# Four-block transformer on one core: loads of returned rows one step earlier, and keys and values of the sigmoid attention four blocks ahead

## The chip, the core and the metric

The kernel runs on one core of a Trainium2 chip. The metric is device time in microseconds of one execution; lower is better. Before the change the median of three runs is 1732.98 us (1728.78 to 1743.31).

## The reference

x has 128 sequences of 64 tokens with 128 features, 8192 tokens in all; the context has the same shape. Eight residual blocks follow each other: four attentions over the context, and a feed-forward part after each. The two attentions that the change touches are these (cut):

```python
    def _layernorm(x, axis=-1, eps=1e-05): ...            # no scale, no shift
    def _L1_xattn_ref(q, k, v, Wq, bq, Wk, bk, Wv, bv):   # QK_DIM = 32
        qp = jnp.einsum('bsd,ed->bse', q, Wq) + bq
        kp = jnp.einsum('bsd,ed->bse', k, Wk) + bk
        vp = jnp.einsum('bsd,ed->bse', v, Wv) + bv
        z = jax.nn.sigmoid(jnp.einsum('bqe,bke->bqk', qp, kp) / scale)
        return jnp.einsum('bqk,bkd->bqd', z, vp)
    ...
    x = x + _L0_ffn_ref(_layernorm(x), ...)               # experts: two rows return per token
    x = x + _L1_xattn_ref(_layernorm(x), ctx_1024, ctx_1024, ...)
    ...
    x = x + _L2_ffn_ref(_layernorm(x), ...)               # one expert: one row returns per token
    x = x + _L3_xattn_ref(_layernorm(x), mask, ctx_1024, ctx_1024, ...)   # softmax attention
    x = x + _L3_ffn_ref(_layernorm(x), ...)               # best of 16: scale and bias by token
    return x
```

## The kernel before

x stays in SBUF (`res.x`, `x_sb`) through all phases. The tokens are cut into NB = 16 blocks of 512 tokens, a block being four tiles of 128 tokens. The phases a, f/i, b, h, c/j and d run one after the other with a barrier between them; in each, the five engines run programs of their own that are written out by hand, and semaphores order them. `run_steps` calls a function `step(s, q, h)` for each step s, with q = s mod 4; a step works on several blocks at different stages, and the order of the lines in `step` is the order on that engine. `after(engine, semaphore, n)` waits until the semaphore has reached n and does nothing for n of 0 or less.

The feed-forward experts write their results, sorted by expert, to DRAM (`routed0.back` two rows per token, `routed2.back` one). The attention phase after them reads them back in the order of the tokens. `Returned` (L1544) holds a ring of four blocks, `y`; its `load(engine, i, q)` (L1557) issues one DMA of 256 KB per choice, two in phase b and one in phase d, after the block three earlier has been added.

Phase b (`phase_sigmoid_attention`, L782) is the sigmoid attention. The sync engine (SP) issues for block i the returned rows and then the block of the transposed context, `ctxT`, which has two slots: its `load` waits until the values of block i-2 are through TensorE (`v_ps`). VectorE (DVE) in step s adds the returned rows of block s+3 to x (L913, L918), takes its statistics, adds the attention of block s to x (`residual`, L928) and copies the values of block s+1 out of PSUM (`values`, L923). GpSimd (POOL) makes the reciprocal deviations (L340). TensorE (PE) in step s makes the keys (L824), queries (L835) and values (L829) of block s+1, the attention of block s (`attend`, L852), transposes block s+2 (`turn`, L818) and makes the scores of block s+1 (L843). ScalarE (ACT) makes the sigmoids of block s (L874), the key of block s+1 (L879), the normalised block s+2 (L356), the query (L884) and copies the transposed block (L889). `kT` has one slot and `val` two. `SelectedBias.values` (ACT) and `.low` (DVE, L2642) at the start of phase b prepare a constant of phase h.

Phase d (`phase_masked_attention_and_affine`, L948) runs the last attention and the last expert step together, five blocks deep. VectorE in step s adds the returned rows of block s+3 (`add_returned`, L1206), works on the routing of block s-3, ends with the result of block s-4 (`finish`, L1282). TensorE in step s begins with `turn_prob` (L1046) and `expert` (L1088), then queries (L1028), `attend` (L1054), `turn_back` (L1061), `turn_front` (L1022), offsets (L1033), `hidden` (L1067), `pick` (L1080), scores (L1038) and `route` (L1073). The sync engine's step s before the change is

```python
                if 1 <= s and s + 3 < NB:
                    returned.load(sp, s + 3, (q + 3) % 4)
                if s + 2 < NB:
                    load_transposed(s + 2, q % 2)
                if s + 1 < NB:
                    load(s + 1, (q + 1) % 2)
                if 4 <= s:
                    store(s - 4, q % 2)
```

`load_transposed` (L981) waits for the scores of two blocks earlier, `load` (L986) for the attention of two blocks earlier, and `store` (L990) for VectorE's result of block s-4.

Of the kernel before, what the change touches and what calls it, by code (L numbers as in the profile page):

```python
# [14 lines left out]
ACT = mybir.ActivationFunctionType  # L15
# [8 lines left out]
P = 128  # L24
D = 128
# [3 lines left out]
TB = 4  # L29
BLK = TB * P  # L30
# [751 lines left out]
def phase_sigmoid_attention(nc, res, sem, bias):  # L782
    ph = Phase(nc, "b")
    w, col = res.w_qkv1, res.cols
    ln, returned = JointNorm(nc, ph, sem, res, None), Returned(nc, ph, sem, res, res.routed0)
    xhat, ctxT = ph.sb("xhat", [P, 2, TB, D]), ph.sb("ctxT", [P, 2, BLK])
    xT, qT, kT = (ph.sb(n, [P, BLK]) for n in ("xT", "qT", "kT"))
    val, sig = ph.sb("val", [P, 2, TB, D]), ph.sb("sig", [P, BLK])
    bank_t, bank_q, bank_k, bank_v, bank_s0, bank_s1, bank_o = (ph.ps(f"bank{i}") for i in range(7))
    bank_s = [bank_s0, bank_s1]  # L790
    ctx_in = [sem(f"b_ctx_in{p}") for p in range(2)]
# [5 lines left out]
    with nc.Block() as block:  # L797
        @block.sync
        def _(sp):
            def load(i, p):  # L800
                after(sp, v_ps, i - 1)
                sp.dma_start(ctxT[:, p, :], res.ctxT_dram[:, bass.ds(i * BLK, BLK)]).then_inc(ctx_in[p], 16)

            for i in range(NB):
                returned.load(sp, i, i % 4)
                load(i, i % 2)

        @block.gpsimd
        def _(pool):
# [2 lines left out]
        @block.tensor  # L812
        def _(pe):
            def turn(i, p):
                pe.wait_ge(ln.front_done, i + 1)
                after(pe, xT_done, i)
                for t in range(TB):
                    op = pe.transpose(bank_t[:, bass.ts(t, P)], xhat[:, p, t, :], res.ident[:, :])  # L818
                op.then_inc(xT_ps, 1)

            def keys(i, p, half):
                pe.wait_ge(ctx_in[p], 16 * (half + 1))
                after(pe, k_done, i)
                pe.matmul(bank_k[:, :], w[:, 1, :], ctxT[:, p, :], start=True, stop=True).then_inc(k_ps, 1)  # L824

            def values(i, p):
                after(pe, v_done, i)
                for t in range(TB):
                    op = pe.matmul(bank_v[:, bass.ts(t, P)], ctxT[:, p, bass.ts(t, P)], w[:, 2, :], start=True, stop=True)  # L829
                op.then_inc(v_ps, 1)  # L830

            def queries(i):
                pe.wait_ge(xT_done, i + 1)
                after(pe, q_done, i)
                pe.matmul(bank_q[:, :], w[:, 0, :], xT[:, :], start=True, stop=True).then_inc(q_ps, 1)  # L835

            def scores(i, p):
                after(pe, sig_done, i - 1)
                pe.matmul(bank_s[p][:, :], res.batch_rows_b[:, :], res.batch_off_b[:, :], start=True, stop=True)
                pe.wait_ge(k_done, i + 1)  # L840
                pe.wait_ge(q_done, i + 1)
                for t in range(TB):
                    op = pe.matmul(bank_s[p][:, bass.ts(t, P)], kT[:, bass.ts(t, P)], qT[:, bass.ts(t, P)],  # L843
                                   start=False, stop=True, skip_group_check=True)
                op.then_inc(score_ps, 1)

            def attend(i, p):
                pe.wait_ge(sig_done, i + 1)
                pe.wait_ge(v_done, i + 1)
                after(pe, x_done, i)  # L850
                for t in range(TB):
                    op = pe.matmul(bank_o[:, bass.ts(t, P)], sig[:, bass.ts(t, P)], val[:, p, t, :], start=True, stop=True)  # L852
                op.then_inc(att_ps, 1)

            def step(s, q, h):
                if 0 <= s + 1 < NB:
                    keys(s + 1, (q + 1) % 2, (s + 1) // 2)
                    queries(s + 1)
                    values(s + 1, (q + 1) % 2)
                if 0 <= s:  # L860
                    attend(s, q % 2)
                if 0 <= s + 2 < NB:
                    turn(s + 2, q % 2)
                if 0 <= s + 1 < NB:
                    scores(s + 1, (q + 1) % 2)

            run_steps(step, -2, NB)

        @block.scalar
        def _(act):  # L870
            def sigmoids(i, p):
                act.wait_ge(score_ps, i + 1)
                after(act, att_ps, i)
                act.activation(sig[:, :], bank_s[p][:, :], ACT.Sigmoid, scale=scale).then_inc(sig_done, 1)  # L874

            def key(i):
                act.wait_ge(k_ps, i + 1)
                after(act, score_ps, i)
                act.activation(kT[:, :], bank_k[:, :], ACT.Identity, bias=col[:, 8:9]).then_inc(k_done, 1)  # L879

            def query(i):
                act.wait_ge(q_ps, i + 1)
                after(act, score_ps, i)
                act.activation(qT[:, :], bank_q[:, :], ACT.Identity, bias=col[:, 7:8]).then_inc(q_done, 1)  # L884

            def turned(i):
                act.wait_ge(xT_ps, i + 1)
                after(act, q_ps, i)
                act.activation(xT[:, :], bank_t[:, :], ACT.Copy).then_inc(xT_done, 1)  # L889

            def step(s, q, h):
                if 0 <= s:
                    sigmoids(s, q % 2)
                if 0 <= s + 1 < NB:
                    key(s + 1)
                if 0 <= s + 2 < NB:
                    ln.normalise(act, s, s + 2, 0, xhat[:, q % 2, :, :], xT_ps, s + 1)
                if 0 <= s + 1 < NB:
                    query(s + 1)
                if 0 <= s + 2 < NB:  # L900
                    turned(s + 2)

            bias.values(act)
            run_steps(step, -2, NB)

        @block.vector
        def _(dve):
# [11 lines left out]

            def values(i, p):  # L920
                dve.wait_ge(v_ps, i + 1)
                after(dve, att_ps, i - 1)
# [7 lines left out]
            def step(s, q, h):  # L930
# [17 lines left out]
def phase_masked_attention_and_affine(nc, res, sem):  # L948
# [27 lines left out]
    with nc.Block() as block:  # L976
        @block.sync
        def _(sp):
# [2293 lines left out]
```

## Time and profile before

| | us |
|---|---|
| median of three runs | 1732.98 |
| lowest and highest run | 1728.78, 1743.31 |
| the profiled execution | 1745.75 |
| its span, first to last instruction | 1743.7 |
| TensorE busy | 1392.5 (80%) |
| VectorE busy | 1179.0 (68%) |
| ScalarE busy | 915.8 (53%) |
| GpSimd busy | 819.7 (47%) |

The busy shares are means over phases with different limits; the two phases of the change are 835 to 940 us (b) and 1513 to 1744 us (d). The timelines give the start of a group of instructions in us from the span's start, its length, the engine, the line, the operation, output and inputs, how many, and in brackets how long the engine had stood idle before and what ended that. SPq is the sync engine's queue of DMA issues; its rows show when a DMA was issued, not when it landed. PEclk is the granted TensorE clock as a share of 2.4 GHz; it has two levels, 1.2 and 2.4 GHz, and a value between them is a mean over a stretch. A row of the windows gives a stretch and its length, then the busy us (and instructions) of PE, PEld, DVE, ACT and POOL, PEclk, the busy share of the DMA engines and GB/s.

### The profile page before, as it was taken

How to read it: one execution, taken by the hardware profiler on the slowest of the kernel's cores; microseconds unless marked ns; L12 is line 12 of the kernel's file. 1: busy time of each engine (PE TensorE's matmuls, PEld its weight loads, DVE VectorE, ACT ScalarE, POOL GpSimd, SP SyncE). 2: the span in 40 equal slices, each digit the busy share in tenths (PEclk: the TensorE clock that was granted, in tenths of full speed). 3: DMA queues.
4: the chain of work that ended last, by engine and by line, in shares of the span. 5: the costliest groups of instructions: out<-in, count | busy, mean ns of one | idle time of the engine just before them, and what ended most of it. 6: DMA issues, size and time to landing. Idle time of an engine off the chain costs nothing. (4 is left out here: it accounts for less than half of the span.)

```text
span 1743.7 us, 35971 instructions
## 1 busy us (share of the span) xinstructions
PE 1392.5 (80%) x9246; PEld 1153.2 (66%) x9247; DVE 1179.0 (68%) x4220; ACT 915.8 (53%) x2305; POOL 819.7 (47%) x983
## 2 busy tenths in 40 slices
PE   3999979989699999999596555556877488488996
PEld 3878858778599999999374233335766466355664
DVE  3888867787555555555575788885897455457666
ACT  2677643333144444434574788885774133276664
POOL 1222216667434444444222999973777466421111
PEclk9999979999899999999798566656886699788768
DMA  6111001111411111111441000004232222222221
GB/s 235 43 42 42 24 1 44 43 40 45 117 46 54 53 53 52 54 49 49 118 144 33 1 1 0 0 0 146 84 89 60 63 73 74 76 79 80 73 74 43
DMA packets 95274, 104.52 MB, mean 60 GB/s; under 512 B 12756, under 2 KB 70758, under 8 KB 94280
## 3 DMA queue, kind: packets, MB, share of 16 engines
q1 hardware_dynamic: 78512, 67.66, 13.4%
q0 software_dynamic: 12928, 26.67, 4.6%
q10 hardware_dynamic: 3736, 9.07, 1.4%
q8 instruction: 39, 0.64, 0.2%
q14 instruction: 59, 0.48, 0.1%
HBM read 69.73 MB, written 33.62 MB: 59 GB/s over the span
## 5 line engine op out<-in xcount | busy, mean ns | idle before, releaser
L2001 POOL DMA_INDIRECT routed_back<-i_result,i_dest x140 | 136.5, 975 | 209.1 <-ACT i_result L2105 185.7
L2140 DVE TENSOR_TENSOR norm_rows<-norm_rows,i_bank_u 128x512 f32<-128x512 f32 x140 | 96.2, 687 | 152.4 <-ACT norm_rows L2096 152.4
L1482 POOL DMA_INDIRECT routed_rows_in<-norm_rows,f_row_slot x128 | 127.5, 996 | 68.0 <-issue 68.0
L2096 ACT ACTIVATE norm_rows<-i_bank_g 128x512 f32<-128x512 f32 x140 | 83.6, 597 | 115.5 <-PE i_bank_u L2052 115.5
L2065 PE MATMUL i_bank_y<-down_sb,norm_rows 128*128 x1120 | 138.1, 277 | 0.0
L2065 PEld LDWEIGHTS i_bank_y<-down_sb,norm_rows 128*128 128x128 f32 x1120 | 131.8, 193 | 0.2
L2052 PE MATMUL i_bank_g<-i_x_hi,i_mine 128*128 128x256 f32 x560 | 114.1, 296 | 2.5 <-DVE i_x_lo L2128 2.5
L340 POOL TENSOR_TENSOR d_ln_rstd<-d_ln_var,minus_half 128x8 f32<-128x8 f32 (+1 forms) x20 | 28.6, 1430 | 178.3 <-DVE d_ln_var L332 174.5
L2052 PE MATMUL i_bank_u<-i_x_hi,i_mine 128*128 128x256 f32 x560 | 107.1, 284 | 0.0
L1732 ACT ACTIVATE f_silu<-f_bank_g 128x512 f32<-128x512 f32 x64 | 38.2, 597 | 126.8 <-PE f_bank_u L1669 121.7
L1903 POOL DMA_INDIRECT routed_back<-j_result,j_dest x72 | 70.4, 978 | 46.0 <-issue 19.3
L2105 ACT ACTIVATE i_result<-i_bank_y,i_dest 128x128 f32<-128x128 f32 x140 | 43.9, 364 | 91.0 <-PE i_bank_y L2065 91.0
L2135 DVE CAST i_mine<-f_parts 128x2048 fp32r x70 | 85.7, 1225 | 7.7 <-PEq L1626 7.3
L2052 PEld LDWEIGHTS i_bank_g<-i_x_hi,i_mine 128*128 128x128 f32 x560 | 86.9, 192 | 3.4 <-DVE i_x_lo L2128 3.1
L122 POOL TENSOR_TENSOR a_ln_rstd<-a_ln_var,minus_half 128x4 f32<-128x4 f32 x16 | 16.1, 1009 | 154.9 <-DVE a_ln_var L116 154.9
L2052 PEld LDWEIGHTS i_bank_u<-i_x_hi,i_mine 128*128 128x128 f32 x560 | 87.5, 192 | 0.0
L2806 PE MATMUL h_bank_h<-h_ident,h_u 128*128 128x128 f16 x256 | 32.2, 304 | 62.0 <-ACT h_u L2861 58.6
L2052 PE MATMUL i_bank_u<-i_x_lo,i_mine 128*128 128x256 f32 x280 | 79.4, 284 | 0.0
L2052 PE MATMUL i_bank_g<-i_x_lo,i_mine 128*128 128x256 f32 x280 | 79.4, 283 | 0.0
L1679 PE MATMUL f_bank_y<-down_sb,f_hid 128*128 128x128 f32 x512 | 72.1, 285 | 7.7 <-DVE f_hid L1815 7.5
L1679 PEld LDWEIGHTS f_bank_y<-down_sb,f_hid 128*128 128x128 f32 x512 | 64.6, 193 | 17.6 <-DVE f_hid L1815 15.1
L1482 POOL DMA_INDIRECT routed_rows_in<-norm_rows,c_row_slot x64 | 63.2, 987 | 22.5 <-issue 22.2
(412 smaller groups left out, 4557.8 us busy)
## 6 DMA issues: line engine op xcount, KB each, us to landing
i_rows<-routed_rows_in SPq DMA_DIRECT2D x70, 130.0 KB, 2.2
b_returned_y<-routed_back SPq DMA_DIRECT2D x32, 256.0 KB, 3.6
j_rows<-routed_rows_in SPq DMA_DIRECT2D x72, 64.5 KB
x_sb<-in_x SPq DMA_DIRECT2D x16, 256.0 KB, 2.8
a_ctxT<-in_ctxT SPq DMA_DIRECT2D x16, 256.0 KB, 2.7
b_ctxT<-in_ctxT SPq DMA_DIRECT2D x16, 256.0 KB
c_ctxT<-in_ctxT SPq DMA_DIRECT2D x16, 256.0 KB, 3.3
c_ctx<-in_ctx SPq DMA_DIRECT2D x16, 256.0 KB, 2.9
```

The costliest lines, as they stand in the source:

```text
L1482: pool.indirect_dma_start(out=self.r.rows_in, out_offset=bass.IndirectOffsetOnAxis(ap=index, axis=0), in_=rows[:, c, p, t, :], in_offset=N ...
L1679: op = pe.matmul(bank_y[:, bass.ts(t, P)], hid[:, c % 2, bass.ts(t, P)], down[:, SH, c, :], start=(c == 0 and t == 0), stop=(c == CH - 1), ...
L1732: act.activation(silu[:, c % 2, :], bank_g[c % 2][:, :], ACT.Silu).then_inc(silu_done, 1)
L1903: pool.indirect_dma_start(out=self.r.back, out_offset=bass.IndirectOffsetOnAxis(ap=self.dest[:, e:e + 1], axis=0), in_=self.result[:, q, : ...
L2001: pool.indirect_dma_start(out=routed.back, out_offset=bass.IndirectOffsetOnAxis(ap=dest[:, q, a, 0:1], axis=0), in_=result[:, q % 2, a, :] ...
L2052: op = pe.matmul(bank[k][:, bass.ts(a, WIDE)], mine[:, p, w, bass.ts(c, P)], x[:, p, :], start=(term == 0), stop=(term == 2))
L2065: op = pe.matmul(bank_y[p][:, bass.ts(a, D)], hid[:, p, c // 2, c % 2, bass.ts(a, P)], down[:, bass.ds(e, 1), c, :].rearrange("p a d -> p ...
L2096: act.activation(silu[:, k, :, :], bank_g[k][:, :].rearrange("p (a n) -> p a n", a=2), ACT.Silu).then_inc(silu_done, 1)
L2105: op = act.activation(result[:, p, a, :], bank_y[p][:, bass.ts(a, D)], ACT.Copy, scale=share[:, q, a, 1:2])
L2135: dve.tensor_copy(mine[:, p, :, :], parts[:, bass.ds(e, 1), :, :].rearrange("p e k n -> p (e k) n")).then_inc(mine_done, 1)
L2140: dve.tensor_tensor(hid[:, p, k, :, :], silu[:, k, :, :], bank_u[k][:, :].rearrange("p (a n) -> p a n", a=2), ALU.mult)\
L2806: op = pe.transpose(bank_h[k][:, t, c, :], low_half(u[:, p, 2 * k + t, bass.ts(c, P)]), ident16[:, :])
```

## The change

In phase d the sync engine loads the returned rows of block s+4 in step s, from step 0 on, where it loaded those of block s+3 from step 1 on. In phase b the rings of `ctxT`, `kT` and `val` have four slots each. The keys and values of blocks 0 and 1 are made ahead of the steps, and step s makes those of block s+4. The sync engine loads the context one block further ahead, and waits there for the values of block i-4 instead of i-2. The operation `bias.low` moves on VectorE from the phase's start to the end of step NB-3.

```diff
-    xhat, ctxT = ph.sb("xhat", [P, 2, TB, D]), ph.sb("ctxT", [P, 2, BLK])
-    xT, qT, kT = (ph.sb(n, [P, BLK]) for n in ("xT", "qT", "kT"))
-    val, sig = ph.sb("val", [P, 2, TB, D]), ph.sb("sig", [P, BLK])
+    xhat, ctxT = ph.sb("xhat", [P, 2, TB, D]), ph.sb("ctxT", [P, 4, BLK])
+    xT, qT, kT = ph.sb("xT", [P, BLK]), ph.sb("qT", [P, BLK]), ph.sb("kT", [P, 4, BLK])
+    val, sig = ph.sb("val", [P, 4, TB, D]), ph.sb("sig", [P, BLK])
...
             def load(i, p):
-                after(sp, v_ps, i - 1)
+                after(sp, v_ps, i - 3)
                 sp.dma_start(ctxT[:, p, :], res.ctxT_dram[:, bass.ds(i * BLK, BLK)]).then_inc(ctx_in[p], 16)
 
-            for i in range(NB):
+            returned.load(sp, 0, 0)
+            load(0, 0)
+            load(1, 1)
+            for i in range(1, NB):
                 returned.load(sp, i, i % 4)
-                load(i, i % 2)
+                if i + 1 < NB:
+                    load(i + 1, (i + 1) % 4)
...
             def step(s, q, h):
+                if s + 4 < NB:
+                    keys(s + 4, q)
                 if 0 <= s + 1 < NB:
-                    keys(s + 1, (q + 1) % 2, (s + 1) // 2)
                     queries(s + 1)
-                    values(s + 1, (q + 1) % 2)
+                if s + 4 < NB:
+                    values(s + 4, q)
                 if 0 <= s:
-                    attend(s, q % 2)
+                    attend(s, q)
...
-                    scores(s + 1, (q + 1) % 2)
-
+                    scores(s + 1, (q + 1) % 2, (q + 1) % 4)
+
+            for i in range(2):
+                keys(i, i)
+                values(i, i)
             run_steps(step, -2, NB)
...
                 if 0 <= s:
                     sigmoids(s, q % 2)
-                if 0 <= s + 1 < NB:
-                    key(s + 1)
+                if s + 4 < NB:
+                    key(s + 4, q)
...
             bias.values(act)
+            for i in range(2):
+                key(i, i)
             run_steps(step, -2, NB)
...
                 if 0 <= s:
                     residual(s)
-                if 0 <= s + 1 < NB:
-                    values(s + 1, (q + 1) % 2)
-
-            bias.low(dve)
+                if -2 <= s and s + 4 < NB:
+                    values(s + 4, q)
+                if s == -3:
+                    values(0, 0)
+                    values(1, 1)
+                if s == NB - 3:
+                    bias.low(dve)
+
             run_steps(step, -3, NB)
...
             def step(s, q, h):
-                if 1 <= s and s + 3 < NB:
-                    returned.load(sp, s + 3, (q + 3) % 4)
+                if s + 4 < NB:
+                    returned.load(sp, s + 4, q)
                 if s + 2 < NB:
                     load_transposed(s + 2, q % 2)
```

The sync engine's queue at the start of phase d, before, from the first context block (`d_ctx`) on; `d_returned_y` are the returned rows:

```order
L986 DMA d_ctx<-in_ctx 128x512
L981 DMA d_ctxT<-in_ctxT 128x512 [waits a_vc_done]
L982 DMA d_mask<-in_mask_rows 2x512
L986 DMA d_ctx<-in_ctx 128x512
L1557 DMA d_returned_y<-routed_back 128x4x128 [waits a_xT_ps]
L981 DMA d_ctxT<-in_ctxT 128x512 [waits a_vc_done]
```

And the same place of the change:

```order
L1001 DMA d_ctx<-in_ctx 128x512
L1572 DMA d_returned_y<-routed_back 128x4x128 [waits a_xT_ps]
L996 DMA d_ctxT<-in_ctxT 128x512 [waits a_vc_done]
L997 DMA d_mask<-in_mask_rows 2x512
L1001 DMA d_ctx<-in_ctx 128x512
L1572 DMA d_returned_y<-routed_back 128x4x128 [waits a_xT_ps]
```

The fifth load of returned rows (block 4) moved ahead of the third context block, and each later one moved by one step with it; the queue reads alike from there on, with a block one higher in each such row.

VectorE at the start of phase b, before (`h_b_sel` is the constant of phase h, `b_returned_y` the returned rows, `b_ln_*` the statistics):

```order
L2642 TENSOR_TENSOR h_b_sel<-h_b_sel,up_sb 32x2048 [waits a_ln_stats_done]
L913 TENSOR_TENSOR x_sb<-x_sb,b_returned_y 128x512 [waits a_wlo_done]
L918 TENSOR_TENSOR x_sb<-x_sb,b_returned_y 128x512 [waits a_xhi_done]
L312 BN_STATS b_ln_stats<-x_sb 128x6 [waits a_xT_done]
L312 BN_STATS b_ln_stats<-x_sb 128x6 x3
L323 BN_AGGR b_ln_moments<-b_ln_stats 128x2 [waits a_ln_var_done]
L323 BN_AGGR b_ln_moments<-b_ln_stats 128x2 x3
L332 TENSOR_SCALAR b_ln_var<-b_ln_moments 128x4 [waits a_ln_rstd_done]
L913 TENSOR_TENSOR x_sb<-x_sb,b_returned_y 128x512 [waits a_chi_done]
```

And in the change (`b_val` are the values):

```order
L924 TENSOR_TENSOR x_sb<-x_sb,b_returned_y 128x512 [waits a_wlo_done]
L929 TENSOR_TENSOR x_sb<-x_sb,b_returned_y 128x512 [waits a_xhi_done]
L312 BN_STATS b_ln_stats<-x_sb 128x6 [waits a_xT_done]
L312 BN_STATS b_ln_stats<-x_sb 128x6 x3
L323 BN_AGGR b_ln_moments<-b_ln_stats 128x2 [waits a_ln_var_done]
L323 BN_AGGR b_ln_moments<-b_ln_stats 128x2 x3
L332 TENSOR_SCALAR b_ln_var<-b_ln_moments 128x4 [waits a_ln_rstd_done]
L934 TENSOR_TENSOR b_val<-b_bank,rows_sb 128x512 [waits a_vc_done] x2
L924 TENSOR_TENSOR x_sb<-x_sb,b_returned_y 128x512 [waits a_chi_done]
```

The constant left the start, and two value operations, which wait for TensorE, came between the rows of block 0 and those of block 1. (The names of semaphores in these rows are those of phase a, whose numbers the later phases use again.)

TensorE at the start of phase b, before: one transposed block, then keys, queries and values of block 0.

```order
L818 MATMUL b_bank<-ident_sb,b_xhat 128x128 [waits a_x_in1]
L818 MATMUL b_bank<-ident_sb,b_xhat 128x128 x3
L824 MATMUL b_bank<-b_ctxT,w_qkv_sb 128x512 [waits a_xlo_done]
L835 MATMUL b_bank<-b_xT,w_qkv_sb 128x512 [waits a_qc_ps]
L829 MATMUL b_bank<-w_qkv_sb,b_ctxT 128x128 x4
```

And in the change:

```order
L828 MATMUL b_bank<-b_ctxT,w_qkv_sb 128x512 [waits a_xlo_done]
L833 MATMUL b_bank<-w_qkv_sb,b_ctxT 128x128 x4
L828 MATMUL b_bank<-b_ctxT,w_qkv_sb 128x512 [waits a_vc_ps,a_kc_ps]
L833 MATMUL b_bank<-w_qkv_sb,b_ctxT 128x128 [waits a_vx_ps]
L833 MATMUL b_bank<-w_qkv_sb,b_ctxT 128x128 x3
L828 MATMUL b_bank<-b_ctxT,w_qkv_sb 128x512 [waits a_vc_ps,a_kc_done]
L833 MATMUL b_bank<-w_qkv_sb,b_ctxT 128x128 [waits a_vx_ps]
L833 MATMUL b_bank<-w_qkv_sb,b_ctxT 128x128 x3
L822 MATMUL b_bank<-ident_sb,b_xhat 128x128 [waits a_x_in1]
```

Keys and values of three blocks moved ahead of the first transposed block.

## Rows read from the trace of the kernel before

**Rows 1.** Waits of phase d: us in total, times, longest us.

```profile
DVE x_sb L1206 <- DMA d_returned_y<-routed_back: 32.6, 10, 4.8
```

**Rows 2.** Sync queue's timeline, phase d: first and last of nine stores.

```profile
1574.65 0.35 SPq L990 DMA_DIRECT2D out_dram<-d_result  x1
1575.11 0.38 SPq L1557 DMA_DIRECT2D d_returned_y<-routed_back  x1
...
1681.30 0.34 SPq L990 DMA_DIRECT2D out_dram<-d_result  x1
```

**Rows 3.** Timeline of all engines, one step of phase d.

```profile
1608.71 1.13 DVE L1220 SCALAR_TENSOR_TENSOR x_sb<-d_bank_o,d_inv,x_sb 128x128 f32<-128x128 f32 x4
...
1612.30 0.17 DVE L332 TENSOR_SCALAR d_ln_var<-d_ln_moments 128x8 f32<-128x8 f32 x1
...
1614.86 1.65 ACT L356 ACTIVATE norm_rows<-x_sb,d_ln_shift,d_ln_rstd 128x128 f32<-128x128 f32 x4 [0.16 <-POOL d_ln_shift L344]
...
1617.33 1.14 DVE L1206 SCALAR_TENSOR_TENSOR x_sb<-d_returned_y,routed_share,x_sb 128x128 f32<-128x128 f32 x4 [3.48 <-DMA d_returned_y<-routed_back]
...
1618.63 0.20 ACT L1132 ACTIVATE d_thg<-d_glog 128x4 f32<-128x4 f32 x1 [2.12 <-DVE d_glog L1227]
...
1619.24 0.16 DVE L1234 TENSOR_SCALAR d_sgate<-d_thg 128x4 f32<-128x4 f32 x1
...
1621.49 1.13 DVE L1220 SCALAR_TENSOR_TENSOR x_sb<-d_bank_o,d_inv,x_sb 128x128 f32<-128x128 f32 x4
```

**Rows 4.** Windows: eight steps of phase d; eight steps of phase b.

```profile
1574.65:1681.30 106.65, 94.22 (x417) 64.45 (x417) 72.22 (x400) 68.45 (x190) 16.84 (x25) 0.73 0.26 80
...
871.36:914.12 42.76, 42.14 (x258) 30.94 (x256) 29.93 (x96) 31.60 (x64) 10.91 (x22) 1.00 0.49 141
```

**Rows 5.** Timeline of TensorE in phase d: parts of steps at either clock level.

```profile
1621.24 1.06 PE L1061 MATMUL d_bank_p<-ident_sb,norm_rows 128*128 128x128 f32 x4
...
1637.68 0.76 PE L1061 MATMUL d_bank_p<-ident_sb,norm_rows 128*128 128x128 f32 x4
1638.28 0.60 PE L1022 MATMUL d_bank_t<-ident_sb,d_xhat 128*128 128x128 f32 x4
...
1645.09 1.12 PE L1028 MATMUL d_bank_q<-d_xT,w_q_sb 128*128 128x512 f32 x2
...
1699.72 1.12 PE L1028 MATMUL d_bank_q<-d_xT,w_q_sb 128*128 128x512 f32 x2
...
1701.57 0.60 PE L1061 MATMUL d_bank_p<-ident_sb,norm_rows 128*128 128x128 f32 x4
```

**Rows 6.** Timeline of ScalarE in phase b: sigmoids of blocks 1, 11, 12 and 15.

```profile
858.69 0.60 ACT L874 ACTIVATE b_sig<-b_bank 128x512 f32<-128x512 f32 x1 [0.81 <-PE b_bank L843]
...
915.47 0.60 ACT L874 ACTIVATE b_sig<-b_bank 128x512 f32<-128x512 f32 x1 [0.81 <-PE b_bank L843]
...
920.81 0.60 ACT L874 ACTIVATE b_sig<-b_bank 128x512 f32<-128x512 f32 x1 [0.81 <-PE b_bank L843]
...
937.01 0.60 ACT L874 ACTIVATE b_sig<-b_bank 128x512 f32<-128x512 f32 x1 [2.50 <-PE b_bank L843]
```

**Rows 7.** Timeline of all engines, start of phase b.

```profile
836.02 0.51 SPq L802 DMA_DIRECT2D b_ctxT<-in_ctxT  x1
...
842.55 0.69 DVE L913 TENSOR_TENSOR x_sb<-x_sb,b_returned_y 128x512 f32<-128x512 f32 x1 [0.35 <-DMA b_returned_y<-routed_back]
...
845.40 0.69 DVE L913 TENSOR_TENSOR x_sb<-x_sb,b_returned_y 128x512 f32<-128x512 f32 x1
...
846.10 1.12 PE L818 MATMUL b_bank<-ident_sb,b_xhat 128*128 128x128 f32 x4 [20.65 <-ACT b_xhat L356]
...
847.01 1.92 PE L824 MATMUL b_bank<-b_ctxT,w_qkv_sb 128*128 128x512 f32 x2
...
851.07 0.35 SPq L802 DMA_DIRECT2D b_ctxT<-in_ctxT  x1
...
856.83 0.69 DVE L913 TENSOR_TENSOR x_sb<-x_sb,b_returned_y 128x512 f32<-128x512 f32 x1 [5.06 <-DMA b_returned_y<-routed_back]
```

More of the change, by code:

```diff
@@ L785, in phase_sigmoid_attention @@
     ln, returned = JointNorm(nc, ph, sem, res, None), Returned(nc, ph, sem, res, res.routed0)
-    xhat, ctxT = ph.sb("xhat", [P, 2, TB, D]), ph.sb("ctxT", [P, 2, BLK])
-    xT, qT, kT = (ph.sb(n, [P, BLK]) for n in ("xT", "qT", "kT"))
-    val, sig = ph.sb("val", [P, 2, TB, D]), ph.sb("sig", [P, BLK])
+    xhat, ctxT = ph.sb("xhat", [P, 2, TB, D]), ph.sb("ctxT", [P, 4, BLK])
+    xT, qT, kT = ph.sb("xT", [P, BLK]), ph.sb("qT", [P, BLK]), ph.sb("kT", [P, 4, BLK])
+    val, sig = ph.sb("val", [P, 4, TB, D]), ph.sb("sig", [P, BLK])
     bank_t, bank_q, bank_k, bank_v, bank_s0, bank_s1, bank_o = (ph.ps(f"bank{i}") for i in range(7))
     bank_s = [bank_s0, bank_s1]
-    ctx_in = [sem(f"b_ctx_in{p}") for p in range(2)]
+    ctx_in = [sem(f"b_ctx_in{p}") for p in range(4)]
     xT_ps, xT_done = sem("b_xT_ps"), sem("b_xT_done")
@@ L819, in turn, with keys @@
                 op.then_inc(xT_ps, 1)
-            def keys(i, p, half):
-                pe.wait_ge(ctx_in[p], 16 * (half + 1))
+            def keys(i, p):
+                pe.wait_ge(ctx_in[p], 16 * (i // 4 + 1))
                 after(pe, k_done, i)
@@ L835, in queries, with scores @@
                 pe.matmul(bank_q[:, :], w[:, 0, :], xT[:, :], start=True, stop=True).then_inc(q_ps, 1)
-            def scores(i, p):
+            def scores(i, p, k):
                 after(pe, sig_done, i - 1)
@@ L842, in scores, with attend @@
                 for t in range(TB):
-                    op = pe.matmul(bank_s[p][:, bass.ts(t, P)], kT[:, bass.ts(t, P)], qT[:, bass.ts(t, P)],
+                    op = pe.matmul(bank_s[p][:, bass.ts(t, P)], kT[:, k, bass.ts(t, P)], qT[:, bass.ts(t, P)],
                                    start=False, stop=True, skip_group_check=True)
                 op.then_inc(score_ps, 1)
-            def attend(i, p):
+            def attend(i, v):
                 pe.wait_ge(sig_done, i + 1)
@@ L851, in attend @@
                 for t in range(TB):
-                    op = pe.matmul(bank_o[:, bass.ts(t, P)], sig[:, bass.ts(t, P)], val[:, p, t, :], start=True, stop=True)
+                    op = pe.matmul(bank_o[:, bass.ts(t, P)], sig[:, bass.ts(t, P)], val[:, v, t, :], start=True, stop=True)
                 op.then_inc(att_ps, 1)
             def step(s, q, h):
+                if s + 4 < NB:
+                    keys(s + 4, q)
                 if 0 <= s + 1 < NB:
-                    keys(s + 1, (q + 1) % 2, (s + 1) // 2)
                     queries(s + 1)
-                    values(s + 1, (q + 1) % 2)
+                if s + 4 < NB:
+                    values(s + 4, q)
                 if 0 <= s:
-                    attend(s, q % 2)
+                    attend(s, q)
                 if 0 <= s + 2 < NB:
@@ L874, in sigmoids, with key @@
                 act.activation(sig[:, :], bank_s[p][:, :], ACT.Sigmoid, scale=scale).then_inc(sig_done, 1)
-            def key(i):
+            def key(i, k):
                 act.wait_ge(k_ps, i + 1)
-                after(act, score_ps, i)
-                act.activation(kT[:, :], bank_k[:, :], ACT.Identity, bias=col[:, 8:9]).then_inc(k_done, 1)
+                after(act, score_ps, i - 3)
+                act.activation(kT[:, k, :], bank_k[:, :], ACT.Identity, bias=col[:, 8:9]).then_inc(k_done, 1)
             def query(i):
@@ L921, in values @@
                 dve.wait_ge(v_ps, i + 1)
-                after(dve, att_ps, i - 1)
+                after(dve, att_ps, i - 3)
                 dve.tensor_tensor(val[:, p, :, :], bank_v[:, :].rearrange("p (t d) -> p t d", t=TB), bv, ALU.add).then_inc(v_done, 1)
```

## The prediction

> **What bounds the kernel now.** I read the list of waits of the two phases that the diff touches, then the sync queue's own timeline beside VectorE's, then TensorE's and ScalarE's timelines. Times are from the profiled execution: 1745.75 us, span 1743.7 us.
>
> Phase d (1513 to 1744 us) runs in steps of one block. In the list of its waits VectorE stands still 32.6 us in 10 places for returned rows [rows 1]. The sync queue shows why: it stores block s-4 when VectorE ends step s, and only then issues the load of the rows with which VectorE begins the next step. At 1574.65 the store goes out, at 1575.11 the load [rows 2]. VectorE waits for the whole transfer, 3.48 us in the step that begins at 1617.33 [rows 3]. Eight steps are cut off by the stores at 1574.65 and 1681.30, so they took 106.65 us, 13.3 each [rows 2]. In each of these steps such a load is waited for, so a step is transfer plus VectorE's own work. The windows over the same stretch show TensorE busy 94.22 us at a mean granted clock of 0.73, and VectorE 72.22 us, 9.0 a step [rows 4]. TensorE is thus no free engine there: at the lower of its two clock levels (1.2 GHz) a gapless step from one turn back of a block to the next took 1637.68 - 1621.24 = 16.44 us. At the higher level (2.4 GHz) the pieces are 6.81 us (1638.28 to 1645.09), 1.85 us (1699.72 to 1701.57) and 0.60 us: 9.26 us [rows 5].
>
> Phase b (835 to 940 us) has the same kind of wait, but there it mostly hides. Its sigmoids follow each other by 920.81 - 915.47 = 5.34 us [rows 6], and between 871.36 and 914.12 TensorE is busy 42.14 of 42.76 us at clock 1.00 [rows 4]: TensorE is the bound. The wait hurts only at the start, where the load of block 3's rows stands behind a context load that waits until 851.07; VectorE stands 5.06 us until 856.83 [rows 7].
>
> **The change in phase d.** It removes no instruction and adds none: 16 loads of 256 KB before and after, each one step sooner. The load for step s+1 is issued at the beginning of the sync queue's step s, behind the store that ends step s-1. Its own condition (the block that last used the buffer was added) has been met for three steps. From issue to VectorE's use there is a whole step instead of nothing. A transfer is waited for 3.3 us on the mean (32.6 us in ten places [rows 1]), so with a step of 10 us or more over 6 us are left, and the wait goes to zero. Behind the moved load stand the context and mask loads of two blocks ahead; they are issued as before.
>
> What is late next is a ring of dependences. VectorE's variance ends at 1612.30 + 0.17 = 1612.47. GpSimd's power and ScalarE's normalisation behind it end at 1614.86 + 1.65 = 1616.51: 4.04 us. Then ScalarE's gate, 0.20 us and some 0.1 us of handing over; then VectorE from the gate's scale to the residual, 1619.24 to 1621.49: 2.25 us; then residual to variance, 1608.71 to 1612.47: 3.76 us. The ring is 10.35 us [rows 3]. It is longer than VectorE's own 9.0 and TensorE's 9.26 at the high level, so 10.35 us is the least that a step can take. When TensorE falls to its low level behind the expert matmuls, query projection and attention (1.85 us at the high level) take as much again, and the residual waits for them: 10.35 + 1.85 = 12.2 us, the other end. Both kinds of step are in the trace and I take a value nearer the middle, 11.0 us: with no wait for a transfer left, TensorE comes to these matmuls earlier than it does now, so that a dip costs only part of its 1.85 us.
>
> Eight steps: 106.65 - 8 x 11.0 = **18.65 us** saved, between 106.65 - 8 x 12.2 = 9.05 and 106.65 - 8 x 10.35 = 23.85. The earlier first steps win nothing, since residuals there wait for TensorE; the last steps load no rows, and I leave them as they are.
>
> **The change in phase b.** The work is the same (16 keys, 16 values, 16 context loads), but four blocks of keys and values come before the first score instead of one. The sync queue no longer stops at block 2, so the 5.06 us wait goes. The price is at the start. TensorE idles until 846.10 now [rows 7]; the keys of block 0 could start when the first context lands. Issued at 836.02 behind two loads of rows [rows 7], it lands some 3 to 6 us later (the spread of this phase's loads); I take 840.8 as an estimate. At the low level keys take 1.92 us [rows 7] and values about as much: 844.5. VectorE now has the values of blocks 0 and 1 in front of block 1's rows. The first ends at 845.3, the second (keys and values of block 1 at the high level, 0.9 us each, then 0.7 us) at 847.2; now it starts block 1's rows at 842.55 [rows 7]. From there everything follows as now: rows, statistics and variance take 845.40 - 842.55 = 2.85 us, GpSimd 1.9, normalisation 1.65, the query 0.7, the score 1.0 (the present lengths in the same timeline). The first score ends about 855.9 instead of 853.3, and sigmoid 1 starts near 861.6 instead of 858.69 [rows 6]: 2.9 us lost.
>
> Then eleven steps with TensorE full, 5.35 us each as now: sigmoid 12 at 920.45, before 920.81. So the gaps that go (the 7.5 us step behind the 5.06 us wait, and some 1.7 us later) give back the 2.9 us. In the last four steps keys and values are already made. Without them ScalarE's sequence sets the step: sigmoid 0.6, normalisation 1.55, query 0.7, then score 1.0 and 0.4 of handing over, 4.3 us; twice this and 3.1 us without normalisation are 11.7 us, where 937.01 - 920.81 = 16.2 us stand now [rows 6]. The moved 2.28 us bias operation runs on VectorE under these sigmoids, which leave it over 3 us a step, and costs nothing; were it behind the last residual instead, it would cost 2.3 us. Gain **4.9 us**; from 2.3 (the first score 5.5 us late) to 7.7 (not late).
>
> **Sum.** 18.65 + 4.9 = 23.55 us, 1745.75 - 23.55 = 1722.2 us for the profiled execution. That execution is 12.8 us above the median of the runs shown, 1732.98 us, and the saving does not depend on what made it so; for the median I forecast 1732.98 - 23.55 = **1709 us**.
>
> **The rivals.**
>
> *TensorE stays at the high level.* Every step takes the ring's 10.35 us: 23.85 + 4.9 = 28.75 us, 1704 us. For it: in phase b, fed without gaps, the clock was 1.00 [rows 4]. Against it: the slow step of 16.44 us had no gap either [rows 5]. The Trainium skill ("TensorE: Matmul & The Clock Gate", section on HAM oscillation) says that a loop which waits for a transfer each time falls to the half rate each time, and stays fast once the waits go; by that rule this rival would hold, and only phase b's rows agree.
>
> *TensorE's clock stays at the mean of 0.73.* It then spends 0.46 of the time at the high level, and as the bound it needs 1 / (0.46/9.26 + 0.54/16.44) = 12.1 us a step: 106.65 - 96.8 + 4.9 = 14.75 us, 1718 us. For it: the dips stand behind the expert matmuls, which stay. Against it: part of the low clock follows the idle gaps that go.
>
> *TensorE at the low level in most steps: slower.* Step by step it can take 16.44 us, as it did once in these eight, and no wait hides that. With k such steps the eight take 88 + 5.44 k; from k = 5 on the kernel is slower than before, and with all eight it loses 24.9 - 4.9 = 20 us: 1753 us. Against it: such a stretch ended by itself in a step.
>
> *The start of phase b eats its end.* VectorE's two value operations in front of block 1, cold keys and more transfers at once delay the first score by 7.8 us; phase b gives 0 and the time is 1733 - 18.65 = 1714 us.
>
> *The load is no earlier.* If the sync queue is held elsewhere (a context load waiting for TensorE's scores ahead of it), the wait in d remains: 1728 us. The queue order speaks against it.
>
> **How the numbers follow.** Chances: forecast 0.45, high clock 0.17, mean clock 0.22, phase b nothing 0.08, low clock 0.05, no earlier load 0.03. About 1% (17 us) is what a measurement can tell from no change: faster by more are the high clock, most of the forecast and half of the b rival, 0.62; slower only the worst of the low clock, 0.04; the rest is within. The range 1697 to 1725 takes in 9.05 and 23.85 us for d with both ends for b, and a slow stretch of TensorE more or less.
>
> **What would show it.** In the changed profile the wait of VectorE for returned rows in phase d should be gone from ten places to one or two, stores should follow each other by about 11 us, and the granted clock between them should be above 0.73. In phase b the first sigmoid should be later, the last three closer than 4.5 us. Wrong would be: stores still 12.5 us apart or more with TensorE busy all the time (the clock rivals), VectorE still waiting for rows, or a phase b that ends no earlier.

## The result, and the profile after

| | before | after |
|---|---|---|
| median, lowest and highest, us | 1735.76, 1728.78 to 1743.31 | 1712.18, 1709.75 to 1713.89 |
| ratio, 95% interval | 1 | 0.9862 [0.9816, 0.9909] |
| profiled execution, us | 1745.75 | 1710.57 |
| phase b, start to last sigmoid | 102.01 | 97.46 |
| phase d, first load of rows to first store | 61.67 | 63.24 |
| phase d, eight steps between stores | 106.65 | 81.66 |
| phase d, ninth store to the end | 62.40 | 60.87 |

Start of phase b is ScalarE's first instruction of it (835.00 before, 832.76 after). The medians differ by 23.6 us (15.8 to 31.9 by the interval) and the forecast was 23.55 us; the median forecast was 1709 us and 1712.18 came. The two profiled executions differ by 35.2, chiefly because that of before lay 10 us above its own median. Of this difference 5.6 us lie in front of phase b and between b and d, where no instruction was changed. The code of phase d stands 15 lines lower in the changed kernel.

VectorE's waits of phase d after the change (us in total, times, longest), which answers to [rows 1]:

```profile
DVE x_sb L1221 <- DMA d_returned_y<-routed_back: 2.1, 1, 2.1
```

The sync queue of after; the first and last store answer to [rows 2]:

```profile
1566.07 0.35 SPq L1005 DMA_DIRECT2D out_dram<-d_result  x1
1566.53 0.38 SPq L1572 DMA_DIRECT2D d_returned_y<-routed_back  x1
...
1577.11 0.35 SPq L1005 DMA_DIRECT2D out_dram<-d_result  x1
...
1647.73 0.34 SPq L1005 DMA_DIRECT2D out_dram<-d_result  x1
```

The windows of after, over the eight steps, over the first of them and over a later one, answer to [rows 4]:

```profile
1566.07:1647.73 81.66, 75.36 (x440) 52.86 (x438) 72.05 (x400) 69.47 (x194) 16.86 (x25) 0.97 0.33 101
...
1566.07:1577.11 11.04, 10.93 (x68) 8.28 (x66) 9.04 (x51) 9.59 (x26) 2.11 (x4) 0.93 0.32 98
...
1608.02:1617.95 9.93, 8.98 (x55) 6.40 (x55) 9.03 (x51) 8.63 (x25) 2.11 (x4) 1.00 0.34 109
```

The wait is gone but for the phase's first load, and the clock rose from 0.73 to 0.97; it is still below 1.00 in the first three of the eight steps and is 1.00 in the last five. Six steps take 9.93 us and two, in which TensorE has no gap, 11.05. In before, six took 12.69 on the mean, one 14.10 and one 16.44. The 25.0 us are 6 x (12.69 - 9.93) = 16.6, 16.44 - 9.93 = 6.5 and 14.10 - 9.93 = 4.2, less 2.2 for the two of 11.05.

One step of after in the timeline, for the ring of dependences that the prediction added up from [rows 3]:

```profile
1606.44 0.17 DVE L332 TENSOR_SCALAR d_ln_var<-d_ln_moments 128x8 f32<-128x8 f32 x1
...
1609.00 1.65 ACT L356 ACTIVATE norm_rows<-x_sb,d_ln_shift,d_ln_rstd 128x128 f32<-128x128 f32 x4 [0.45 <-POOL d_ln_shift L344]
...
1610.56 0.19 ACT L1147 ACTIVATE d_thg<-d_glog 128x4 f32<-128x4 f32 x1
...
1610.78 0.17 DVE L1249 TENSOR_SCALAR d_sgate<-d_thg 128x4 f32<-128x4 f32 x1 [0.73 <-ACT d_thg L1147]
...
1611.57 1.05 PE L1069 MATMUL d_bank_o<-d_ctx,d_probT 128*128 128x128 f32 x8
...
1612.80 1.10 DVE L1235 SCALAR_TENSOR_TENSOR x_sb<-d_bank_o,d_inv,x_sb 128x128 f32<-128x128 f32 x4
...
1616.37 0.17 DVE L332 TENSOR_SCALAR d_ln_var<-d_ln_moments 128x8 f32<-128x8 f32 x1
```

From one variance's end to the next, 1606.61 to 1616.54, are 9.93 us: the normalisation ended at 1610.65 (4.04), the gate's scale started at 1610.78 (0.13), the residual started at 1612.80 (2.02), and the next variance ended (3.74).

Phase b of after, its start, for [rows 7]:

```profile
838.27 2.08 PE L828 MATMUL b_bank<-b_ctxT,w_qkv_sb 128*128 128x512 f32 x2 [15.05 <-DMA b_ctxT<-in_ctxT]
...
841.05 0.25 POOL L344 TENSOR_SCALAR b_ln_shift<-b_ln_shift 128x4 f32<-128x4 f32 x1
...
844.84 0.69 DVE L934 TENSOR_TENSOR b_val<-b_bank,rows_sb 128x512 f32<-128x512 f32 x1 [2.06 <-PE b_bank L833]
845.45 0.68 DVE L924 TENSOR_TENSOR x_sb<-x_sb,b_returned_y 128x512 f32<-128x512 f32 x1
...
846.35 1.63 ACT L356 ACTIVATE b_xhat<-x_sb,b_ln_shift,b_ln_rstd 128x128 f32<-128x128 f32 x4
```

and its sigmoids of blocks 1, 12 and 15, for [rows 6]:

```profile
859.61 0.60 ACT L883 ACTIVATE b_sig<-b_bank 128x512 f32<-128x512 f32 x1 [0.81 <-PE b_bank L847]
...
918.41 0.60 ACT L883 ACTIVATE b_sig<-b_bank 128x512 f32<-128x512 f32 x1 [0.81 <-PE b_bank L847]
...
930.22 0.60 ACT L883 ACTIVATE b_sig<-b_bank 128x512 f32<-128x512 f32 x1 [1.70 <-PE b_bank L847]
```

Counted from the phase's start, sigmoid 1 is 3.2 us later than before, sigmoid 12 0.2 earlier, and the last 4.55 earlier. The shift of block 0 is ready at 841.3, but ScalarE normalises that block only at 846.35, behind three keys, and VectorE adds block 1's rows behind two values.

VectorE's waits for returned rows in phase b (us in total, times, longest), before and then after:

```profile
DVE x_sb L913 <- DMA b_returned_y<-routed_back: 21.8, 13, 5.1
DVE x_sb L924 <- DMA b_returned_y<-routed_back: 10.2, 1, 10.2
```

The one wait that is left is that for the phase's first rows.

### The profile page after: what moved, and what is told of

The parts are those of the page before. It is cut to its first block and busy times, and to the rows that moved or that the text cites. A ratio compares the mean times of both kernels' runs of the same rounds, so it can differ in the third digit from the quotient of the medians.

```text
span 1708.6 us, 35957 instructions
## 1 busy us (share of the span) xinstructions
PE 1374.0 (80%) x9237; PEld 1141.0 (67%) x9247; DVE 1178.9 (69%) x4220; ACT 914.2 (54%) x2305; POOL 819.2 (48%) x983
## 5 line engine op out<-in xcount | busy, mean ns | idle before, releaser
L1694 PEld LDWEIGHTS f_bank_y<-down_sb,f_hid 128*128 128x128 f32 x512 | 63.8, 191 | 18.0 <-DVE f_hid L1830 15.6
```

What stands on the lines that cost most here:

```text
L1694: op = pe.matmul(bank_y[:, bass.ts(t, P)], hid[:, c % 2, bass.ts(t, P)], down[:, SH, c, :], start=(c == 0 and t == 0), stop=(c == CH - 1), ...
```

## Experiments

**Each phase alone (`d_only`, `b_only`) and the kernel before once more (`before_again`).** `d_only` is the kernel before with this edit; `b_only` the changed kernel without it.

```diff
-                if 1 <= s and s + 3 < NB:
-                    returned.load(sp, s + 3, (q + 3) % 4)
+                if s + 4 < NB:
+                    returned.load(sp, s + 4, q)
```

> The kernel before with the sync queue's edit in phase d alone. Theory (phase d holds most of the gain: a step sheds its wait for the load, 3.3 us, and is left with the ring of VectorE, GpSimd and ScalarE): eight steps between the stores near 82 us instead of 106.65, VectorE's waits for returned rows from ten places to one; time 17 to 25 us under the kernel before, ratio 0.986 to 0.990. Rival (half of the 24.9 us between the two profiles belongs to one disturbed execution of the kernel before, with its single step of 16.44 us): 10 to 14 us, ratio 0.992 to 0.994.

> The changed kernel with the old sync queue in phase d, so phase b's edits alone. Theory (3.2 us lost at the start of phase b, won back by the gaps that go and by four shorter last steps): phase b 4.6 us shorter, ratio 0.996 to 0.999 and phase d as before, VectorE waiting in ten places for returned rows. Rival (the shorter phase b is given back before phase d, or phase d takes part of it): ratio 1.000 or a phase d that differs by more than 3 us from that of the kernel before.

> The kernel before, unchanged, for a second profile of phase d. Theory (the 32.6 us of waiting are in the order of the sync queue): again ten waits of 3.3 us, steps of 12.5 to 13.5 us between the stores, granted clock under 0.8 there; ratio 1.000. Rival (the first profile was an unlucky one, with its step of 16.44 us): a phase d shorter by 4 us or more than the 230.7 us of the first profile.

`d_only`: 1713.65 against 1736.42 us, ratio 0.9862 [0.9837, 0.9886]; eight steps 81.67, clock 0.96, VectorE's waits for returned rows 2.5 us in two places. `b_only`: 0.9990 [0.9973, 1.0006], phase b 97.45 and eight steps 109.07, with ten such waits in phase d (31.6 us). `before_again`: 1.0007 [0.9981, 1.0032]. Its windows over the eight steps:

```profile
1570.36:1675.33 104.97, 92.08 (x430) 64.53 (x430) 72.26 (x400) 70.03 (x192) 16.85 (x25) 0.79 0.26 81
```

Phase d's edit alone gives the ratio of the whole change, and its rival of 10 to 14 us falls. In `before_again` the sign that I had named for the rival came: phase d took 224.0 us instead of 230.7. But 5.2 us of this lie in the last steps, and the eight steps, which the change is about, differ by 1.7 only. A step of 16.4 us is no accident of one execution: the profiles of `before` and `before_again` have one, that of `b_only` two (that of `b_ring`, below, none). Phase b's edits give between a gain of 4.7 us and a loss of 1 in `b_only`'s time; the profile's gain up to the last sigmoid is not seen in full there.

The second profile of the kernel before also shows a longer phase b. It starts at 829.66; the sigmoids of blocks 4, 5 and 15 are

```profile
871.84 0.60 ACT L874 ACTIVATE b_sig<-b_bank 128x512 f32<-128x512 f32 x1 [0.81 <-PE b_bank L843]
879.35 0.60 ACT L874 ACTIVATE b_sig<-b_bank 128x512 f32<-128x512 f32 x1 [0.81 <-PE b_bank L843]
...
934.71 0.60 ACT L874 ACTIVATE b_sig<-b_bank 128x512 f32<-128x512 f32 x1 [2.50 <-PE b_bank L843]
```

The last comes 105.05 us after the start, where `before` has 102.01 and `d_only`, with the same phase b, 103.03. Two steps behind the start take 7.5 and 7.7 us instead of 5.35, and just ahead of them VectorE waits 4.0 and 3.1 us for returned rows.

**Where phase b's gain comes from (`b_ring`).** The kernel before with the context ring alone; keys and values stay one block ahead.

```diff
-    xhat, ctxT = ph.sb("xhat", [P, 2, TB, D]), ph.sb("ctxT", [P, 2, BLK])
+    xhat, ctxT = ph.sb("xhat", [P, 2, TB, D]), ph.sb("ctxT", [P, 4, BLK])
...
-                after(sp, v_ps, i - 1)
+                after(sp, v_ps, i - 3)
...
-                load(i, i % 2)
+                load(i, i % 4)
```

> The kernel before with only the context loads of phase b in a ring of four, so that the sync queue no longer stops; keys and values are still made one block ahead. Theory (the change has two effects in phase b: the queue's stop costs about 3.5 us behind block 1, the four last steps without keys and values give 4.5 us, and the early keys cost 3.2 us): VectorE's wait of 5.06 us goes, sigmoid 2 comes 2 to 3 us earlier, last sigmoid 98.5 to 100 us from the start of the phase, where the kernel before has 102.0 and the changed one 97.5. Rival (the queue's stop costs nothing, the gain is all in the last steps): last sigmoid 101.5 or later.

Ratio 0.9975 [0.9948, 1.0002]. Sigmoids of blocks 0, 12 and 15 (the phase starts at 832.55):

```profile
851.37 0.60 ACT L874 ACTIVATE b_sig<-b_bank 128x512 f32<-128x512 f32 x1
...
915.03 0.60 ACT L874 ACTIVATE b_sig<-b_bank 128x512 f32<-128x512 f32 x1 [0.81 <-PE b_bank L843]
...
930.63 0.60 ACT L874 ACTIVATE b_sig<-b_bank 128x512 f32<-128x512 f32 x1 [2.50 <-PE b_bank L843]
```

The last sigmoid comes 98.08 us after the start, and VectorE no longer waits for returned rows: 3.9 of the 4.55 us between the first two profiles come from the sync queue that no longer stops, a little more than expected; against the other two profiles of the old phase b it is 5.0 and 7.0. The keys and values ahead add 0.6: they cost 3.2 at the start and shorten the last steps from 15.6 to 11.8.

**Another order at the start of phase b (`b_start`, `b_start2`, `b_start2_again`).** ScalarE's side of `b_start`, and what `b_start2` adds (TensorE and VectorE follow the same order):

```diff
-            for i in range(2):
-                key(i, i)
-            run_steps(step, -2, NB)
+            key(0, 0)
+            ln.normalise(act, -2, 0, 0, xhat[:, 0, :, :], xT_ps, -1)
+            turned(0)
+            key(1, 1)
+            query(0)
+            key(2, 2)
+            ln.normalise(act, -1, 1, 0, xhat[:, 1, :, :], xT_ps, 0)
+            sigmoids(0, 0)
+            turned(1)
+            key(3, 3)
+            run_steps(step, 0, NB)
```

(the line with `sigmoids` is in `b_start2` only.)

> The changed kernel with another order at the start of phase b: TensorE makes keys and values of block 0, then turns block 0 and makes its query ahead of the keys of block 2; ScalarE normalises block 0 behind the first keys; VectorE adds the rows of block 1 ahead of the values of block 1. Theory (the start is late because ScalarE's normalisation of block 0 stands behind three keys and VectorE's rows of block 1 behind two values): first sigmoid 3 to 6 us earlier from the start of the phase than the 22.0 us of the changed kernel, phase b 2 to 4 us shorter, ratio to the kernel before 0.002 lower than the changed kernel's 0.9862. Rival (TensorE is the bound from the first context on, so that an earlier score only moves work behind it): first sigmoid earlier, last sigmoid within 1 us of the changed kernel's 97.4 us from the start of the phase.

> The run before this one on the start of phase b (b_start), with the score and the sigmoid of block 0 also put ahead of the turn of block 1 and of the last of the four keys. Theory (the late first score of the changed kernel is only the order at the start): first sigmoid 17 to 19 us from the start of the phase instead of 22.0, sigmoid 1 at 22 to 25 instead of 26.9, last sigmoid 2 to 4 us earlier than 97.5. Rival (what is won at the start goes into waits of TensorE a few steps on): last sigmoid within 1 us of 97.5.

> The kernel with the second order at the start of phase b again, beside the changed kernel on the same chip. Theory (its last sigmoid comes 1.75 us earlier and nothing behind takes that back): 1 to 3 us under the changed kernel, last sigmoid 95.7 us from the start of the phase. Rival (its lead of 4.8 us in the medians so far): 4 to 6 us under the changed kernel; or no lead at all.

`b_start` missed: first sigmoid 23.26 us after the start, since ScalarE's fourth key stands ahead of it; last 98.73, ratio 0.9855 [0.9830, 0.9881]. In `b_start2` (start 831.53) the first came at 17.67, but the lead shrank:

```profile
849.20 0.60 ACT L892 ACTIVATE b_sig<-b_bank 128x512 f32<-128x512 f32 x1
856.62 0.60 ACT L892 ACTIVATE b_sig<-b_bank 128x512 f32<-128x512 f32 x1 [0.81 <-PE b_bank L847]
...
927.24 0.60 ACT L892 ACTIVATE b_sig<-b_bank 128x512 f32<-128x512 f32 x1 [1.70 <-PE b_bank L847]
```

The last came at 95.71 (1707.37 us), in the repeat at 97.63, against 95.7 expected. Beside `after_again` on one chip the times were the same (1709.97 and 1709.96 us; ratios 0.9827 and 0.9828), and `after_again`'s last sigmoid came at 96.41. So the late first sigmoid is in part a matter of order (17.67 and 19.59 us here, 22.00 and 20.94 in the changed kernel), but mending it won nothing that the time shows, and no version here beats the changed kernel clear of the noise.

**A stall without a transfer (`d_pow3`).** Two spare powers in phase d, ahead of the real one (cut; the buffers they write are left out here):

```diff
+        for spare in self.spares:
+            pool.tensor_tensor(spare[:, c], self.var[:, c], self.res.minus_half[:, c], ALU.pow)
         pool.tensor_tensor(self.rstd[:, c], self.var[:, c], self.res.minus_half[:, c], ALU.pow).then_inc(self.rstd_done, 1)
```

> The changed kernel with GpSimd's power of phase d made three times (two spare ones ahead of the real one, whose results nobody reads): a stall of 2 x 1.67 = 3.3 us in each step, as long as the wait for the load that the change took away, but with no transfer in it. Theory (the ring variance - power - normalisation - gate - residual sets the step, and any stall of that length lowers TensorE's clock): steps of about 13.2 us, eight near 105 us with one slow step, granted clock between them 0.7 to 0.8, ratio to the kernel before 0.997 to 1.003. Rival (the low clock belonged to waiting for a transfer): steps of 13.2 us and a clock above 0.95, no step over 14 us. Rival (TensorE sets the step at 9.9 us): steps of under 12 us.

Windows over the eight steps and two of them, then the attention and the residual of the slower one:

```profile
1579.21:1688.26 109.05, 93.27 (x448) 63.21 (x446) 72.36 (x400) 70.78 (x195) 42.83 (x41) 0.77 0.25 76
1646.91:1660.69 13.78, 11.64 (x56) 8.02 (x56) 9.11 (x51) 8.78 (x25) 5.35 (x6) 0.75 0.24 77
1633.74:1646.91 13.17, 11.94 (x68) 8.29 (x66) 9.01 (x51) 10.05 (x27) 5.35 (x6) 0.91 0.28 82
```

```profile
1653.42 2.08 PE L1072 MATMUL d_bank_o<-d_ctx,d_probT 128*128 128x128 f32 x8 [1.99 <-ACT d_probT L1155]
...
1655.53 1.13 DVE L1238 SCALAR_TENSOR_TENSOR x_sb<-d_bank_o,d_inv,x_sb 128x128 f32<-128x128 f32 x4 [0.50 <-PE d_bank_o L1072]
```

The ring holds: 3.3 us put into it lengthen a step from 9.93 to 13.17. The clock falls to 0.77 with no transfer waited for, so a stall without a load lowers it too; TensorE stands up to 2.2 us for the probabilities in each step. At the low level the residual waits 0.50 us for TensorE, most of the way from 13.17 to 13.78, which six of the eight steps take. No step of 16.4 us came, against the expectation. The ratio, 1.0127 [1.0078, 1.0177], is above the expected one: the power is made 20 times, and I had counted eight steps; the first steps take 75.2 us and the last ones 70.5.

**The gate ahead of the normalisation (`d_gate`).**

```diff
-                if 2 <= s < NB + 2:
-                    ln.normalise(act, s, s - 2, TB, xhat_e[:, (q + 2) % 4, :, :], scaled_done, s - 5)
                 if 3 <= s < NB + 3:
                     gate(s - 3)
                 if 1 <= s <= NB:
                     turned_prob(s - 1)
+                if 2 <= s < NB + 2:
+                    ln.normalise(act, s, s - 2, TB, xhat_e[:, (q + 2) % 4, :, :], scaled_done, s - 5)
```

> The changed kernel with ScalarE's gate and turned probabilities of phase d put ahead of the normalisation of the returned rows. Theory (the ring of 9.93 us is closed by the gate that stands behind that normalisation, so that VectorE waits 0.7 us a step for it): VectorE's wait for the gate goes, a step falls to 9.2 to 9.7 us, eight steps 74 to 78 us against 81.66, phase d 3 to 8 us shorter, ratio to the kernel before 0.981 to 0.985. Rival (TensorE's attention, which ends 0.2 us ahead of the residual, sets the step as well): steps stay at 9.8 to 10.1 us, ratio 0.985 to 0.988.

Slower than the changed kernel: 1718.22 us, ratio 0.9893 [0.9854, 0.9932], beside 1707.37 for `b_start2` on the same chip. The eight steps take 85.52, three of them 10.4 and the others 9.2 to 11.6. VectorE's wait for the gate did go, but new ones came (waits over the eight steps):

```profile
DVE x_sb L1235 <- PE d_bank_o L1069: 6.8, 7, 2.1
DVE d_glog L1242 <- PE d_bank_r L1088: 5.4, 6, 1.9
...
ACT d_thg L1147 <- DVE d_glog L1242: 8.0, 8, 1.9
```

ScalarE now stands still for VectorE's gate input, which waits for TensorE's routing, and the normalisation stands behind it. Both readings missed. The gate's wait was part of the ring, but with the gate first the steps wait elsewhere and longer; that this is one other ring is not shown.

**How early the load must be (`d_late`), the moved bias operation (`bias_start`), and the changed kernel again (`after_again`).**

```diff
-                if s + 4 < NB:
-                    returned.load(sp, s + 4, q)
                 if s + 2 < NB:
                     load_transposed(s + 2, q % 2)
                 if s + 1 < NB:
                     load(s + 1, (q + 1) % 2)
+                if s + 4 < NB:
+                    returned.load(sp, s + 4, q)
```

```diff
-                if s == NB - 3:
-                    bias.low(dve)
...
+            bias.low(dve)
             run_steps(step, -3, NB)
```

> The changed kernel with the load of returned rows in phase d put behind the context load of the same step, which waits for TensorE's attention: the load is issued some 4.5 us later, 5 us ahead of its use, where a transfer takes about 3.3 us. Theory (over 6 us of slack): VectorE's waits for returned rows stay at one or two places, steps 9.9 to 10.2 us, time within 2 us of the changed kernel. Rival (the transfers share the queues with the context's 256 KB and take longer than 5 us there): waits in eight or more places, steps of 10.5 us or more, 4 us or more lost.

> The changed kernel with the bias operation of 2.28 us back at the start of phase b. Theory (at either place it lies beside other work: at the start it delays the first rows by at most 0.5 us, while TensorE waits for the first context): last sigmoid within 0.6 us of the changed kernel's 97.5 us from the start of the phase, time within 2 us. Rival (it delays the first rows and everything behind them by its whole length): last sigmoid 1.5 us or more later.

> The changed kernel, unchanged, for a second profile and more times. Theory (the eight steps of phase d run at the ring of 9.93 us whatever the execution, phase b ends 97.5 us from its start): eight steps 80 to 83 us, clock above 0.95 there, last sigmoid within 0.5 us of 97.5, ratio 0.985 to 0.988. Rival (the 24.9 us between the first two profiles were one lucky execution): eight steps above 86 us or a step of over 13 us.

`d_late`'s sync queue and VectorE's wait in phase d:

```profile
1597.71 0.34 SPq L1005 DMA_DIRECT2D out_dram<-d_result  x1
...
1602.60 0.38 SPq L1572 DMA_DIRECT2D d_returned_y<-routed_back  x1
```

```profile
DVE x_sb L1221 <- DMA d_returned_y<-routed_back: 4.3, 2, 2.3
```

Issued 4.9 us behind the store, the load is still in time: eight steps 81.65, 1708.05 us beside 1709.96 for `after_again`. `bias_start`: 1709.68 us, last sigmoid at 97.97; the bias is free at either end, within 0.5 us of the first profile of the changed kernel. `after_again`: 0.9828 [0.9799, 0.9857], eight steps 83.42, clock 0.93, last sigmoid at 96.41: each a little outside what was expected. Three steps took 11.05 to 11.45 us and five 9.93, none over 13, so the rival falls.

## Why the prediction was right, and where it was not

**The wait in phase d goes: right.** Ten places became one, and `d_late` shows that half a step of lead is enough. The load's own condition is that the block four earlier, which used the buffer, has been added (not three earlier, as stated ahead of the prediction).

**What a step is left with: mis-sized.** The term "11.0 us" measured 10.2 (81.66 / 8), and "10.35 us is the least that a step can take" is refuted by 9.93. Eight steps saved 25.0 us in the two profiles; over all profiles with the old load (106.65, 104.97, 109.07, 100.59, mean 105.3) and the new one (81.66, 81.67, 80.61, 81.39, 81.68, 81.65, 81.72, 83.42, mean 81.7; `d_gate` and `d_pow3` left out) 23.6, where I had 18.65. What the change saves hangs on the slow steps of the execution that it is compared with: the mean of 81.7 lies 18.9 us below the eight steps of `b_ring`, which has none of 16.4 us, and 27.4 below those of `b_only`, which has two. Two steps of the sum failed. First, the ring was added up from a step at the low clock: its attention took 2.08 us, and the residual at 1621.49 began where it ended:

```profile
1619.38 2.08 PE L1054 MATMUL d_bank_o<-d_ctx,d_probT 128*128 128x128 f32 x8 [1.26 <-ACT d_probT L1137]
```

That made 2.25 of what is 2.02; and the gate starts before the normalisation's row ends, 0.13 where I took 0.30. Both together are the 0.4 between 10.35 and 9.93. Second, I put in 0.65 us a step (11.0 less 10.35) for dips of the clock, which by one of my rivals "stand behind the expert matmuls, which stay". Most of them went with the waits: 0.28 us a step is left over 9.93, from the two steps of 11.05. The rivals in which the clock stays low fell, and no step of 16.4 us came in any of the eight profiles with the new load. Of my two cases it was the high clock, to which I had given 0.17, that described the steps; the Trainium skill ("TensorE: Matmul & The Clock Gate", HAM oscillation), by which the rate stays up once the waits go, agrees with 0.97 here, and `d_pow3` shows that a stall by GpSimd lowers it as a transfer does.

**Phase b: right in size in the profile pair, 4.55 for 4.9.** The parts hold too: sigmoid 1 3.2 us late (2.9), sigmoid 12 0.2 early (0.4), the last steps 11.8 us (11.7). I blamed VectorE alone for the late start; ScalarE's keys ahead of the normalisation hold it as well. "The wait hurts only at the start" does not hold beyond the profile that I read: it costs 4.5 us in later steps of `before_again`, where I had 1.7. Over the three profiles of the old phase b (102.0 to 105.1 us, mean 103.4) and six of the new one (96.4 to 97.6, mean 97.2; the runs with another order or with the bias at the start left out) the phase is 6.2 us shorter, within my range of 2.3 to 7.7. In times it gives less: `b_only` has 1.9 us of medians (a gain of 4.7 to a loss of 1.0), `b_ring` 3.8 (a gain of 9.0 to a loss of 0.3). Why is not shown.

**Ends of phase d as they are: right within their scatter,** which is larger than I knew (below). The first steps take 63.7 us on the mean of the four profiles with the old load and 63.3 of the eight with the new one, the last steps 60.1 and 59.1. **The sum** met the first comparison because a d term 4 to 5 us too small stood beside a b term of which the time shows less: that the two errors cancel, and that 23.55 stands beside 23.6, is luck. In the second comparison the change gave 1739.29 - 1709.96 = 29.3 us. How much of phase b's gain is lost behind it is left open. The scatter of phase d's ends hides it, and so does that of the phases between the last sigmoid and phase d's first load of rows, untouched by any edit: 572.3 to 576.0 us.

## What to carry to other kernels

A load issued behind a store that waits for the last step's result put its transfer, 3.3 us, into every step; look for such a load in the queue's own order, and issue it earlier: here 5 us ahead of its use, half a step, was enough. When a stall is removed from a loop, add up the ring of dependences that is left from rows at the high clock, link by link from start to start, and do not carry over all of the clock dips of the loop with the stall. Before making work further ahead, try the deeper buffer alone: here it gave 3.9 of 4.55 us. And take more than one profile of the kernel before: between profiles with the same code in the phase, the old phase b differed by 3 us and eight steps of the old phase d by up to 8.5.

## What was not expected of the hardware

The first and the last steps of phase d differ by more than 6 us between profiles of kernels with the same code in phase d, along with the granted clock. The first steps (first load of rows to first store) and the last steps (ninth store to the end) in `b_start2_again`, and then in `after_again`:

```profile
1504.17:1572.09 67.92, 52.15 (x194) 33.94 (x195) 38.09 (x206) 39.02 (x110) 13.88 (x22) 0.65 0.29 86
...
1653.77:1710.40 56.63, 41.74 (x234) 29.60 (x234) 37.69 (x201) 31.91 (x83) 6.82 (x15) 0.85 0.15 52
```

```profile
1506.46:1567.73 61.27, 44.40 (x200) 28.94 (x200) 38.39 (x206) 39.40 (x111) 13.94 (x22) 0.78 0.32 95
...
1651.15:1710.10 58.95, 44.98 (x242) 32.66 (x241) 37.82 (x201) 32.51 (x84) 6.81 (x15) 0.79 0.15 50
```

The other engines are busy equally long in both; TensorE's busy time moves with the clock. A gain of 2 to 4 us elsewhere is hard to see behind this.
